# A feed-forward network computed for two chunks at once, with 512-column products and weights streamed from DRAM

## The diff under test

The network now works on units: chunk 0, then the pairs (1, 2) to (29, 30), then chunk 31. A unit's two halves each take stages A, B and D of one chunk along. Products have 512 columns (256 in the first and last unit). All eight gate tiles are kept (G), the hidden layers have a buffer of their own each way (H, then G again), and each output tile is accumulated alone in one of four banks over all eight input tiles, high part first. w1, w2, h1 and h2 are rounded to fp32r in the opening and stored in DRAM; every unit reads them again, 20 tiles of 512 KB (two transfers each), through a ring of 6 tiles. w3 stays in SBUF. The elementwise work of C (SiLU, gate, cast, GELU, subtraction) is done on 512 columns. The order of stages A, B and D among C's products, and the order on the other engines, is rewritten to match; the program of all chunks is unrolled as before.

```diff
+UNITS = [[0]] + [[i, i + 1] for i in range(1, CH - 1, 2)] + [[CH - 1]]
+WIDE = 2 * TOK
-        W_1 = sb("W_1", [P, CT, F], F32R)
-        W_2 = sb("W_2", [P, CT, F], F32R)
-        W_h1 = sb("W_h1", [P, FT, F], F32R)
-        W_h2 = sb("W_h2", [P, FT, F], F32R)
         W_3 = sb("W_3", [P, FT, C], F32R)
+        ring = sb("ring", [P, RW, PIECE], F32R)          # RW = 6
+        G = sb("G", [P, 2, FT, WIDE], F32R)
+        H = sb("H", [P, 2, FT, WIDE], F32R)
-        ha = sb("ha", [P, 3, 2, TOK], F32R)
-        hb = sb("hb", [P, 2, FT, TOK], F32R)
...
 # sync engine
+            def store_high(i):
+                eng.wait_ge(w_hi, i + 1)
+                eng.dma_start(rows(HI, i), st_hi[:, i % RING]...).then_inc(put_h[i % RING], 16)
+            def stream_tile(q, lows):
+                for h in range(2):
+                    flat = ring[:, q % RW, 512 * h:512 * h + 512].bitcast(F32)
+                    eng.dma_start(as_tile(flat, t), tile_half(LO if kind == "lo" else HI, t, h)).then_inc(ld_s[q % RW], 16)
+            def stream(u, lows, *steps):
+                for step in steps:
+                    ...
+                            after(eng, c_pe, step, u)     # the tile RW ahead, when this one is used up
+                            stream_tile(q, lows)
...
 # tensor engine: first hidden layer before, both hidden layers after
-            def c_k(n, m, lows):
-                after(eng, c_vec, f"i{m}", n)
-                todo = [(bank[o // 2][:, (o % 2) * TOK:(o % 2 + 1) * TOK], W_h1[:, m, o * P:(o + 1) * P], ha[:, m % 3, part], ...)
-                        for part in range(2) for o in range(FT)]
+            def wide_part(u, step, lows, src, part, between=None):
+                W = tile(tile_at(u, step, lows)).rearrange("p (c x) -> p c x", x=P)
+                out_ = bank[m % 4 if kind == "k" else (m + 2) % 4][:, 0:width(u)]
+                for c in range(FT):
+                    if m == 0 and kind == "k":
+                        after(eng, *((c_pool, f"l{c}") if part else (c_vec, f"i{c}")), u)
+                    elif m == 0:
+                        after(eng, *((c_pool, f"l{8 + c}") if part else (c_act, f"i1{c}")), u)
+                    last = mm(out_, W[:, c], src[:, part, c, 0:width(u)], part == 0 and c == 0, ...)
...
 # tensor engine: the order
-                ffn("w0", "w1", "w2")
-                ffn("k0")
-                ffn("w3", "k1", "w4")
-                ...
+                if j == 0:
+                    w(0, 1)
+                    means()
+                    w(2, 3, 4)
+                    variances()
+                    w(5, 6, 7)
+                    k(0, 0)
+                    k(1, 0)
+                    k(0, 1)
+                    k(1, 1)
+                    kvr()
+                    cm(0)
+                    k(2, 0)
+                    ...
+                else:
+                    k(7, 0)
+                    means()
+                    k(7, 1)
+                    h(0, 0)
+                    h(1, 0)
+                    variances()
+                    ...
+                    var3()
+                    y(0, 1, 2, 3, 4, 5)
+                    tok()
+                    y(6, 7)
```

More of the change, by code:

```diff
@@ L51 @@
 RING = 4
-NLO = 88
-LO_H1, LO_H2, LO_W3 = 16, 48, 80
+RW = 6
+NTILE = 20
+HI, LO = 0, 4 * NPIECE
+NLO = 2 * LO
+UNITS = [[0]] + [[i, i + 1] for i in range(1, CH - 1, 2)] + [[CH - 1]]
+NU = len(UNITS)
+WIDE = 2 * TOK
 COLS = {}
@@ L282, in build @@
         w_dif = sem("w_dif")
+        put_h = [sem(f"put_h{i}") for i in range(RING)]
+        ld_h = [sem(f"ld_h{i}") for i in range(RING)]
         w_lo = sem("w_lo")
+        ld_s = [sem(f"ld_s{i}") for i in range(RW)]
         w_nz = sem("w_nz")
@@ L295, in build @@
         ld_prm = sem("ld_prm")
-        put_o = [sem("put_o0"), sem("put_o1")]
+        put_o = [sem(f"put_o{i}") for i in range(4)]
         su_vec = sem("su_vec")
@@ L332, in build, with straight @@
         block = ctx.enter_context(nc.Block())
[L338 to L356, removed]
+        def straight(stages):
+            for u in range(NU + 1):
+                for j in range(2):
+                    stages(u, j)
@@ L358, in more @@
         def more(n):
-            return not isinstance(n, int) or n + 1 < CH
+            return n + 1 < CH
         def chunk(dram, n):
             return dram[bass.ds(n, 1)].rearrange("o p x -> (o p) x")
[L366 to L379, removed]
-        assert len(pieces) == NPIECE
+        pieces = [w1[:, 0], w1[:, 1], w2[:, 0], w2[:, 1]] + [h1[:, c] for c in range(FT)]
@@ L382, in slot_value, with rounded, highs @@
+        pieces += [w3[:, 4 * j:4 * j + 4].rearrange("p k x -> p (k x)") for j in range(2)] + [h2[:, c] for c in range(FT)]
+        assert len(pieces) == NPIECE
+        def rounded(i):
+            if i in (12, 13):
+                return W_3[:, 4 * (i - 12):4 * (i - 12) + 4].rearrange("p k x -> p (k x)")
+            return st_hi[:, i % RING]
+        def highs(i):
+            return len([n for n in range(i % RING, i, RING) if n not in (12, 13)])
         def slot_value(q):
             return 16 * len(range(q, NPIECE, RING))
[L387 to L400, removed]
+        def rows(base, i):
+            return wlo[base + 4 * i:base + 4 * i + 4].rearrange("m p x -> p m x")
+        def tile_half(base, t, i):
+            if t < 4:
+                at = base + 8 * i + t
+                return wlo[at:at + 5:4].rearrange("c p x -> p c x")
+            first, o = (4, t - 4) if t < 12 else (14, t - 12)
+            at = base + 4 * (first + 4 * i) + o // 2
+            return wlo[at:at + 13:4].rearrange("c p x -> p c x")[:, :, o % 2 * P:o % 2 * P + P]
@@ new lines, in as_tile, with unit_tiles @@
+        def as_tile(flat, t):
+            return flat.rearrange("p (c x) -> p c x", x=2 * P if t < 4 else P)
+        def unit_tiles(lows):
+            tiles = []
+            for step in c_pe.steps:
+                kind, m = step[0], int(step[1])
+                if kind == "y":
+                    tiles += [("y", m, step)] if lows else []
+                elif kind != "w" or m % 2 == 0:
+                    t = m // 2 if kind == "w" else 4 + m if kind == "k" else 12 + m
+                    last = f"w{m + 1}" if kind == "w" else step
+                    tiles += [("hi", t, last), ("lo", t, last)] if lows else [("in", t, last)]
+            return tiles
@@ new lines, in build, with ring_at, tile_at @@
+        tiles_of = {lows: unit_tiles(lows) for lows in (False, True)}
+        def ring_at(u, i, lows):
+            return (RW if lows else 0) + u * len(tiles_of[lows]) + i
+        def tile_at(u, step, lows, low=False):
+            kind, m = step[0], int(step[1])
+            if kind == "y":
+                return ring_at(u, tiles_of[lows].index(("y", m, step)), lows)
+            t = m // 2 if kind == "w" else 4 + m if kind == "k" else 12 + m
+            name = "lo" if low else "hi" if lows else "in"
+            return ring_at(u, [x[:2] for x in tiles_of[lows]].index((name, t)), lows)
@@ L499, in stages @@
[L499 to L529, removed]
@@ new lines, in stream, with store_out @@
+            def stream(u, lows, *steps):
+                for step in steps:
+                    for i, tile in enumerate(tiles_of[lows]):
+                        q = ring_at(u, i, lows) + RW
+                        if u < NU and tile[2] == step and q < ring_at(NU, 0, lows):
+                            after(eng, c_pe, step, u)
+                            stream_tile(q, lows)
+            def store_out(d):
+                after(eng, d_vec, "o", d)
+                eng.dma_start(chunk(out, d), hres[:, slot(d)].rearrange("p c n -> p (c n)")).then_inc(put_o[slot(d)], 16)
@@ new lines, in stages @@
+            def stages(u, j, lows=False):
+                a, b, d = of_half(u, j)
+                if a is not None and more(a):
+                    load_a(a + 1)
+                if b is not None:
+                    load_m(b, 0)
+                    load_m(b, 1)
+                    load_q(b, 0)
+                    load_q(b, 1)
+                if j == 0:
+                    stream(u, lows, "w1", "w3", "w5", "w7", "k0", "k1")
+                else:
+                    stream(u, lows, "k7", "h0", "h1", "h2")
+                if b is not None:
+                    load_m(b, 2)
+                    load_m(b, 3)
+                    load_q(b, 2)
+                stream(u, lows, "k2" if j == 0 else "h3")
+                if d is not None:
+                    store_out(d)
+                if b is not None:
+                    load_q(b, 3)
+                if j == 0:
+                    stream(u, lows, "k3", "k4", "k5", "k6")
+                else:
+                    stream(u, lows, "h4", "h5", "h6", "h7", *[f"y{m}" for m in range(8)])
@@ L534, in _, with stages_low @@
+            def stages_low(u, j):
+                stages(u, j, True)
+            for i in range(9):
+                store_high(i)
```

(359 more changed lines are left out.)

651 lines of the change are left out of this document (219 added, 432 removed).

## What the kernel has to compute

```
h = K(x)                                    # 32 x 256 tokens of 256 channels, from an S4D kernel
h = layernorm(h + rwkv_block(h))            # W_tm, a recurrence in time, W_cm, W_cp
# the part that the change acts on, for every token:
g = silu(h @ w1.T * s1) * (h @ w2.T * s2)   # 256 -> 1024, w1 and w2 ternary times 8
g = gelu(g @ h1.T * sh1)                    # 1024 -> 1024
g = gelu(g @ h2.T * sh2)                    # 1024 -> 1024
out = layernorm(h + g @ w3.T * s3)          # 1024 -> 256
```

## Where the time went without the edit

| | |
|---|---|
| time, median of 3 | 2350.68 us (2349.87 to 2351.68) |
| the profiled execution's own time / its span | 2349.88 / 2348.1 us |
| busy share: TensorE / its weight loads | 96% / 89% |
| busy share: VectorE / ScalarE / GpSimd | 73% / 62% / 48% |
| mean granted clock of TensorE | 0.984 |
| data moved by DMA | 110.37 MB, mean 47 GB/s |
| busy time 1000 to 1100 us: TensorE / VectorE / ScalarE / GpSimd | 99.43 / 76.65 / 63.82 / 48.39 us |

### One profiled run, no edit

How to read it: one execution, slowest core, us unless ns; L and a number is a source line. 1 busy time by engine, 2 the same in 40 slices (tenths; PEclk the granted TensorE clock), 3 DMA queues, 4 the chain that set the end, 5 groups by cost and what they waited for, 6 DMA issues and landing times.

```text
span 2348.1 us, 41493 instructions
## 1 busy us (share of the span) xinstructions
PE 2260.6 (96%) x15268; PEld 2084.8 (89%) x15268; DVE 1723.0 (73%) x3130; ACT 1452.9 (62%) x2702; POOL 1136.0 (48%) x1427
## 2 busy tenths in 40 slices
PE   7669999999999999999999999999999999999997
PEld 3469999999999999999999999999999999999887
DVE  7677777777777777777777777777777777777641
ACT  6536666656666666665666666566666656666644
POOL 3674445444444544444454444445444444544433
PEclk9779999999999999999999999999999999999998
DMA  7221011111101111111111111011111111111100
GB/s 226 75 72 50 26 47 40 41 45 49 49 24 50 40 40 45 50 42 31 49 41 41 45 50 43 30 50 40 41 45 49 36 37 49 37 44 37 41 23 10
DMA packets 145118, 110.37 MB, mean 47 GB/s; under 512 B 59920, under 2 KB 137872, under 8 KB 144912
## 3 DMA queue, kind: packets, MB, share of 16 engines
q1 hardware_dynamic: 140208, 95.80, 14.2%
q10 hardware_dynamic: 4704, 11.87, 1.6%
HBM read 94.81 MB, written 12.58 MB: 46 GB/s over the span
## 4 chain that ended last, share of the span: by engine, by line
PE 61%; DVE 21%; ACT 6%; POOL 6%; issue 6%; ACTq 0%; DMA 0%; DVEq 0%; POOLq 0%
PE bank L1680 32%; PE wide L1680 28%; POOL ha L655 5%; DVE e L1372 4%; DVE kk L1458 3%; DVE kk L1461 3%; DVE mw L1369 2%; ACT L822 2%; DVE e L1421 1%; DVE e L1388 1%; POOL kk L625 1%; DVE Vt L1321 1%; DVE t L1384 1%; DVE V L1317 1%; DVE e L1416 1%
## 5 line engine op out<-in xcount | busy, mean ns | idle before, releaser
L655 POOL TENSOR_TENSOR ha<-gt,ha 128x256 fp32r<-128x256 f32 x512 | 440.1, 865 | 664.0 <-ACT gt L985 437.2
L1680 PE MATMUL wide<-ha,W_h 128*128 128x256 f32 x4096 | 549.2, 287 | 0.0
L1680 PE MATMUL wide<-hb,W_h 128*128 128x256 f32 x4096 | 543.6, 288 | 4.4 <-ACT hb L982 2.7
L1680 PEld LDWEIGHTS wide<-hb,W_h 128*128 128x128 f32 x4096 | 512.5, 189 | 12.8 <-ACT hb L982 4.4
L1680 PEld LDWEIGHTS wide<-ha,W_h 128*128 128x128 f32 x4096 | 511.5, 189 | 6.3
L822 ACT ACT_TABLE_LOAD x293 | 375.9, 1283 | 5.2
L1680 PE MATMUL bank<-hx,W 128*128 128x256 f32 x2048 | 309.7, 295 | 3.3 <-DVE hx L1490 1.8
L1680 PEld LDWEIGHTS bank<-hx,W 128*128 128x128 f32 x2048 | 268.5, 190 | 20.5 <-DVE hres L1513 7.2
L985 ACT ACTIVATE gt<-wide,prm 128x256 f32<-128x256 f32 x512 | 254.6, 497 | 0.2 <-POOL hb L655 0.2
L1680 PE MATMUL bank<-kk,wcs 128*128 128x256 f32 x1024 | 245.0, 383 | 5.0 <-DVE kk L1461 1.6
L1680 PE MATMUL bank<-xn,wcs 128*128 128x256 f32 x1024 | 242.0, 379 | 1.4 <-DVE xn L1445 1.4
(11 more groups left out here) (266 smaller groups left out, 3306.6 us busy)
## 6 DMA issues: line engine op xcount, KB each, us to landing
wcs<-w_cs SPq DMA_DIRECT2D x256, 256.0 KB, 3.4
cin<-c_in SPq DMA_DIRECT2D x64, 128.0 KB, 2.7
st<-h ACTq DMA_DIRECT2D x16, 512.0 KB, 4.4
out<-hres SPq DMA_DIRECT2D x32, 256.0 KB, 3.6
pq<-tpq SPq DMA_DIRECT2D x62, 52.0 KB, 2.4
st<-w ACTq DMA_DIRECT2D x6, 512.0 KB, 5.4
pq<-tpq SPq DMA_DIRECT2D x62, 32.0 KB, 2.3
tpq<-tg_w SPq DMA_DIRECT2D x2, 896.0 KB, 4.5
```

What stands on the lines that cost most here:

```text
L655: eng.tensor_tensor(split_to(u, 1), gt[:, u % 2], split_to(u, 0), ALU.subtract).then_inc(*c_pool.step(f"l{u}"))
L1680: return eng.matmul(out_, w, x, start=start, stop=stop, **kws)
```

## On the chip

The edit cost 14.6% of the run time.

The kernel became slower: 2693.03 us (2690.75 to 2694.66) against 2350.32 us, a ratio of 1.1456 (95% interval 1.1436 to 1.1476), 343 us more. The profiled execution has a span of 2692.4 us.

What follows compares the result with a forecast made beforehand. The prediction took TensorE, busy 96% of the span, to bound the kernel where the change acts. It summed 2351 - 180 (streaming) + 60 (boundaries) + 10 (opening) to about 2240 us, between 2165 and 2330.

Steps and rivals of the forecast that it cites:

- Streaming time: Feed-forward products on TensorE: 512-column fp32r takes 0.215 us against 0.24 to 0.25 for two narrow; 180 us saved over 15 units.
- Boundaries and waits: Gate to first hidden layer: TensorE meets a boundary each unit, as layers no longer interleave; 4 us a unit, 60 us.
- The way to the other side: Gate, subtraction, ScalarE statistics or late tiles stop TensorE 15 us a unit, lowering its clock; near 2410 us; slower: chance 0.11.
- The weight stream in time: DMA queue: some 18,000 packets a unit plus old traffic fill somewhat over half its time; tiles arrive in time through six buffers.
- Opening and ends: First unit and writing the rounded weights cost 10 to 20 us; first and last units stay 256 wide and save nothing.

## Looking back

### Why the prediction was wrong

The forecast was 2240 us, faster; the kernel took 2693 us.

The main cause: the new order of the work. Along with the network, the change rewrote in what order stages A, B and D run between its layers, and VectorE, which executes in order, now comes too late to the results that TensorE's products for the norms and for W_tm wait for. TensorE waits 18.3 us in each unit of two chunks, where it waited 1.2 us, and behind the waits its products run at a lower clock. With only the order mended, at the same widths and the same stream, the kernel took 2378 us: 315 of the 343 us lost came back. Of the 21.7 us a unit that came back with it, 12.4 were idle time and 9.3 were products that ran faster again, so the clock cost about three quarters as much as the waits.

In the forecast's own terms a unit was to gain 8 us (12 of streaming less 4 of waits) and it lost 22.4 us. Of these 30 us the waits make 13, the lower clock behind them 9 (the busy time that came back with the order mended), which the sum had at nothing, and the streaming 8.

Point by point:

- **Streaming time, 180 us saved: mis-sized.** This step took a 512-column fp32r product at the 0.215 us of a full fp32 instruction. It takes 0.233 us. With the order mended, 256-column products of the same network took 0.123 us each, so widening saves 13 ns for a pair, 4.2 us of TensorE's time a unit, and not 12; in the whole kernel, 37 us. The start-to-start time of the fp32r products goes nearly with the columns at both widths (0.46 to 0.48 ns a column), while the full fp32 instruction, taken as twice 256 columns, shows 0.42 ns. That row belonged to another operand type, and the long fp32r burst at the old width was the nearer evidence. On this the Trainium skill, "TensorE: Matmul & The Clock Gate", section "Back-to-back issue gap", states an isolated gap of columns / 2.4 + 2.5 ns at full clock, 216 ns for 512 columns; the fp32r bursts here, with a weight load for each product, don't agree (233 ns).
- **Boundaries and waits, 4 us a unit: the step that failed, in the wrong place and far too small.** TensorE's idle time rose by 17 us a unit. The forecast looked at the feed-forward network's own boundary, where TensorE waits only about 0.4 us a unit (7.4 us in the whole run). It didn't follow stages A and B through the new order of VectorE, where the idle time is: 3.65 us twice a unit for the third norm's sum, 2.7 and 4.3 us for the W_tm mix, 3.2 us for the second norm's sum. The old order had the residual of stage B ahead of the recurrence's third scan; the whole diff has the move. With the order mended the idle time rose by 4.7 us a unit, near the 4 us allowed, but at other places than the forecast named.
- **The way to the other side** named late statistics and a lower clock and gave 2410 us at 15 us a unit. Late statistics and the lower clock are what the runs show, though the delay came through VectorE's order and not through ScalarE's GELUs or late tiles. It still counted the 180 us of streaming, and it had no price for the clock (9.3 us a unit).
- **The weight stream in time: right.** The forecast's own numbers (17 units of 18,000 packets and 140,208 old ones at 38 ns, over 16 engines and 2240 us) give 47% of the queue's time, not over half; measured are 35.9%, or 33 ns a packet (0.359 x 16 x 2692 us / 474992). Without the stream the kernel takes 2690 us, the same within the spread of either.
- **Opening and ends, 10 to 20 us: about right.** By an estimate from the mean unit, 7 us of the loss lie outside the 15 wide units (343 - 15 x 22.4), and some 20 us with the order mended.

The mended order still ends 28 us above the kernel before. The units make only some 8 us of it: 0.5 us each, from 4.2 us less busy time and 4.7 us more idle time. The other 20 us lie in the opening and the ends, and what they consist of wasn't separated. An order without the remaining waits wasn't tried, nor was the mended order without the stream.

### What to carry to other kernels

When a diff reorders several in-order engines at once, follow for each small product of the saturated engine the last producer on the other engines and what now stands ahead of it; here 17 us of waits a unit outweighed 4 us of streaming. Count such waits again for the clock that they can cost, here three quarters of their length. Before counting on wider products, take start-to-start times (burst less one record, over count less one) from products of the same operand type, and where the trace has none at the new width, time some: if the time goes with the columns, wider ones give little.

### What the runs showed of the hardware

The granted clock fell after waits of only 2.7 to 4.3 us. Eight W_tm products took 3.56 us (clock 0.54 in that stretch) behind a wait of 2.67 us, and 1.99 us (clock 1.00) behind the same wait of 2.67 us in the run where only the third norm's steps came earlier; so the length of the wait alone doesn't decide it, and what else does wasn't separated. The two stretches, of the kernel after and of that run:

```profile
1037.69:1041.04 3.35, 3.35 (x8) 0.54 0.00 0
```

```profile
1131.62:1133.46 1.84, 1.83 (x9) 1.00 0.00 0
```

Behind a wait of 1.08 us the clock stayed at 1.00. With mean levels between 0.52 and 0.75 in the stretches behind the long waits, TensorE ran there for much of the time at 1.2 of its 2.4 GHz.

VectorE's operations with two SBUF inputs took longer while GpSimd's 512-wide operations ran beside them. Ahead of one of the late sums for the third norm, the third scan of stage A's recurrence and the step behind it took 2.33 and 1.62 us; at the start of the same kernel, with GpSimd idle from 162.3 to 166.4 us, they took 1.36 and 0.69 us:

```profile
163.03 1.36 DVE L1497 TENSOR_TENSOR_SCAN aw<-e 128x576 f32<-128x576 f32 x1
164.42 0.69 DVE L1501 TENSOR_TENSOR e<-aw,vw 128x512 f32<-128x512 f32 x1
```

The Trainium skill, "GPSIMD Engine Reference", section "1. Specifications", says that GpSimd shares its SBUF interface with VectorE and contends with such instructions; the rows agree. These two alone delayed that sum by 1.9 us, about half of TensorE's wait of 3.65 us. The order still comes first: with only the third norm's steps moved forward the scan took 2.32 us (median of 32) as before, and the wait fell to 1.08 us. The new order with GpSimd's operations out of the way wasn't run.
